# Attention loop in batch slots, with separate score banks and shift rows written by ScalarE

### What does this kernel compute?

```python
def xattn(query, key, value, mask, Wq, Wk, Wv, Wo):        # G=4, Hpg=4, dh=32
    Q = (query @ Wq).reshape(b, q_len, G, Hpg, dh) / math.sqrt(dh)
    K = (key @ Wk).reshape(b, kv_len, G, dh)
    V = (value @ Wv).reshape(b, kv_len, G, dh)
    scores = jnp.einsum('bqghd,bkgd->bghqk', Q, K) + m * rel[None, None, None]
    scores = jnp.where(mask[:, None, None, None, :], scores, neg)
    w = jax.nn.softmax(scores, axis=-1)
    out = jnp.einsum('bghqk,bkgd->bqghd', w, V).reshape(b, q_len, G * Hpg * dh)
    return out @ Wo

x = x + xattn(_layernorm(x), ctx, ctx, mask, Wq, Wk, Wv, Wo)
x = x + ffn(_layernorm(x), w_gate, w_up, w_down, ln_weight)
```

### What was edited?

Loops are reordered on all engines by one function `slot(b)` for each. Scores by query use banks 0 and 1, scores by key banks 2 and 3. The shift row becomes four rows, one per head of a group, which ScalarE writes into the stack straight from PSUM, multiplied by 1 or 0 (`shift_pick`); the transfer for it is gone. The bias and shift rows of the stacks lie in DRAM beside keys and queries, so that one transfer loads a whole stack for two groups. The denominators of the four heads are put on different partitions, inverted by one reciprocal of 100 columns, stored to DRAM and loaded spread over the partitions. The output bank is copied to SBUF before it is multiplied.

```diff
+    k_d = nc.dram_tensor("k_scratch", [B, GROUPS, ROWS, KP], F32).ap()
+    q_d = nc.dram_tensor("q_scratch", [B, GROUPS, ROWS, QCOL], F32).ap()
+    r_d = nc.dram_tensor("r_scratch", [2, P, S], F32).ap()
...
+        sq_bank = banks[:, 0:2, :]
+        st_bank = banks[:, 2:4, :]
...  (SyncE)
             def store_q(g):
...
-                for n, part in enumerate((q_hi, q_lo)):
-                    sp.dma_start(q_d[g, n, :, :, :].rearrange("p b q -> p (b q)"), ...
+                for a, part in enumerate((q_hi, q_hi, q_lo)):
+                    for n in range(QG):
+                        b = g * QG + n
+                        sp.dma_start(q_d[b, :, a * DH:(a + 1) * DH, :], ...
...
+            def load_queries(b, h):
...
+                after(sp, s["st_ready"], exps_before(b - 2, h, NT))
+                sp.dma_start(q_st[0:ROWS, b % 2, 2 * h:2 * h + 2, :].bitcast(F32),
+                             q_d[b, 2 * h:2 * h + 2, :, :].rearrange("g a q -> a g q"))...
             def store_keys(b):
-                for n, (part, ready) in enumerate(((k_hi, "kh_saved"), (k_lo, "kl_saved"))):
+                for a, (part, ready) in enumerate(((k_hi, "kh_saved"), (k_lo, "kl_saved"), (k_hi, "kh_saved"))):
...
+            def load_keys(b, h):
+                if h == 0:
+                    sp.wait_ge(s[f"k_out{b % 2}"], 48 * (b // 2 + 1))
+                after(sp, s["st_ready"], exps_before(b - 2, h, NT))
+                sp.dma_start(k_st[0:ROWS, b % 2, 2 * h:2 * h + 2, :].bitcast(F32), ...
+            def store_inverse(b):
+                sp.wait_ge(s["inv_ok"], b + 1)
+                sp.dma_start(r_d[b % 2, :, :], r_sb[:]).then_inc(s["r_out"], 16)
+            def load_inverse(b):
+                sp.wait_ge(s["r_out"], 16 * (b + 1))
+                after(sp, s["norm_done"], b)
+                for g in range(GROUPS):
+                    rows = r_d[b % 2, g * DH:(g + 1) * DH, :].rearrange("(h e) q -> e h q", h=HPG)[0:1, :, :]
+                    sp.dma_start(rden[g * DH:(g + 1) * DH, :, :], rows.broadcast_to([DH, HPG, S])...
+            for b in range(B + 2):
+                if b + 3 < B:
+                    load_ctx(b + 3)
+                if b + 1 < B:
+                    load_queries(b + 1, 0)
+                    store_keys(b + 1)
+                    load_keys(b + 1, 0)
+                    load_queries(b + 1, 1)
+                    load_keys(b + 1, 1)
+                if b > 1:
+                    store_inverse(b - 2)
+                    load_inverse(b - 2)
...  (TensorE)
             def denominators(b):
-                for g in range(GROUPS):
-                    last = nc.tensor.matmul(den_bank[DH * g:DH * (g + 1), 0:QCOL], ones[0:TILE_N[0], 0:DH],
-                                            psum2[0:TILE_N[0], g * QCOL:(g + 1) * QCOL], start=True, stop=True)
+                for n in range(HPG):
+                    for g in range(GROUPS):
+                        last = nc.tensor.matmul(den_bank[DH * g:DH * (g + 1), 0:S], head_rows[0:TILE_N[0], n, :],
+                                                psum2[0:TILE_N[0], g * QCOL + n * S:g * QCOL + (n + 1) * S], ...
+            def slot(b):
                 scores_by_query(b, 0, 0)
+                scores_by_key(b - 1, 0, 1)
+                project_k(b + 1, 0)
+                transpose_shift(b - 1, 1)
+                project_k(b + 1, 1)
                 scores_by_query(b, 0, 1)
+                scores_by_key(b - 1, 0, 2)
+                project_k(b + 1, 2)
+                project_k(b + 1, 3)
                 scores_by_query(b, 0, 2)
+                project_v(b + 1, 0)
+                scores_by_key(b - 1, 1, 0)
+                project_v(b + 1, 1)
                 scores_by_query(b, 0, 3)
+                project_v(b + 1, 2)
+                scores_by_key(b - 1, 1, 1)
+                project_v(b + 1, 3)
+                scores_by_query(b, 1, 0)
                 transpose_shift(b, 0)
+                denominators(b - 2)
+                ctx_transpose(b + 2, 0)
                 scores_by_query(b, 1, 1)
+                scores_by_key(b - 1, 1, 2)
+                weigh_values(b - 1, 0)
+                ctx_transpose(b + 2, 1)
+                scores_by_query(b, 1, 2)
                 scores_by_key(b, 0, 0)
+                ctx_transpose(b + 2, 2)
+                weigh_values(b - 1, 1)
                 scores_by_query(b, 1, 3)
+                ctx_transpose(b + 2, 3)
+                weigh_values(b - 1, 2)
+                transpose_v(b + 1)
...  (ScalarE)
-            def save_shift(b, h):
-                nc.scalar.copy(shift_sb[0:2 * HPG, h, :], work(0)[0:2 * HPG, 0:S]).then_inc(s["shift_saved"], 1)
-                nc.scalar.dma_start(q_st[SHIFT_AT:ST_ROWS, b % 2, 2 * h:2 * h + 2, :]...
+            def put_shift(b, h):
+                for r in range(HPG):
+                    nc.scalar.activation(q_st[SHIFT_AT:AUG_AT, b % 2, 2 * h:2 * h + 2, r * S:(r + 1) * S],
+                                         work(h)[SHIFT_AT:AUG_AT, 0:2 * S].rearrange("p (g q) -> p g q", g=2),
+                                         ACT.Copy, scale=shift_pick[SHIFT_AT:AUG_AT, r:r + 1])...
+            def save_out(b):
+                nc.scalar.copy(o_sb[:, b % 2, :], o_bank[:, 0:QCOL]).then_inc(s["o_saved"], 1)
...  (VectorE)
-            def invert(b, n):
-                nc.vector.reciprocal(rden[:, n, :], den_bank[:, n * S:(n + 1) * S]).then_inc(s["inv_ok"], 1)
+            def invert(b):
+                nc.vector.reciprocal(r_sb[:], den_bank[:, 0:S]).then_inc(s["inv_ok"], 1)
+            def slot(b):
+                split_ctx(b + 1, 3)
+                maxima(b, 0, 0)
+                maxima(b, 0, 1)
+                normalise_out(b - 3)
+                maxima(b, 0, 2)
+                split_keys(b + 1)
+                maxima(b, 0, 3)
+                maxima(b, 1, 0)
+                invert(b - 2)
+                maxima(b, 1, 1)
+                split_ctx(b + 2, 0)
+                maxima(b, 1, 2)
+                split_ctx(b + 2, 1)
+                split_ctx(b + 2, 2)
+                maxima(b, 1, 3)
```

More of the change, by code:

```diff
@@ L38 @@
 AUG = 3
-AUG_AT = 96
+SHIFT_AT = 96
+AUG_AT = SHIFT_AT + HPG
 SLOPE_AT = AUG_AT + 2
-SHIFT_AT = AUG_AT + 5
-SQ_ROWS = SHIFT_AT
-ST_ROWS = SHIFT_AT + 1
+ROWS = AUG_AT + 2 + AUG
 QG = 4
@@ L316, in _ @@
                 if i == 3:
[L317 to L323, removed]
+                    sp.wait_ge(s["q_add_out"], 16 * GROUPS)
+                    sp.dma_start(q_d[:, :, AUG_AT:ROWS, :].rearrange("b g a q -> b g (a q)"),
+                                 q_add_s.rearrange("g a q -> g (a q)").unsqueeze(0)
+                                 .broadcast_to([B, GROUPS, (2 + AUG) * QCOL])).then_inc(s["q_add_in"], 16)
             for j in range(B):
@@ L329, in _ @@
             store_q(NG - 1)
[L332 to L339, removed]
+            def load_queries(b, h):
+                g = b // QG
+                if h == 0:
+                    sp.wait_ge(s[f"qd_in{g % 2}"], 16 * 3 * QG * (g // 2 + 1))
+                after(sp, s["st_ready"], exps_before(b - 2, h, NT))
+                sp.dma_start(q_st[0:ROWS, b % 2, 2 * h:2 * h + 2, :].bitcast(F32),
+                             q_d[b, 2 * h:2 * h + 2, :, :].rearrange("g a q -> a g q")).then_inc(s[f"qk_in{h}{b % 2}"], 16)
@@ new lines, in store_inverse @@
+            def store_inverse(b):
[4 more added lines that the diff above has]
+                after(sp, s["norm_done"], b)
+                for g in range(GROUPS):
+                    rows = r_d[b % 2, g * DH:(g + 1) * DH, :].rearrange("(h e) q -> e h q", h=HPG)[0:1, :, :]
+                    sp.dma_start(rden[g * DH:(g + 1) * DH, :, :], rows.broadcast_to([DH, HPG, S])
+                                 ).then_inc(s["r_in"], 16)
@@ L360, in _ @@
+            sp.wait_ge(s["split_hi"], SPLITS)
+            sp.wait_ge(s["split_lo"], SPLITS)
+            sp.wait_ge(s["aug_in"], 16 * AUG_DMAS)
+            sp.wait_ge(s["q_add_in"], 16)
+            load_queries(0, 0)
+            load_queries(0, 1)
             store_keys(0)
-            load_keys(0)
+            load_keys(0, 0)
+            load_keys(0, 1)
             load_ctx(2)
[L363 to L367, removed]
+            for b in range(B + 2):
@@ L479, in ctx_transpose @@
             def ctx_transpose(b, c):
+                if b >= B:
+                    return
                 if c == 0:
                     pe.wait_ge(s[f"ctx_in{b % 2}"], 48 * (b // 2 + 1))
[L482 to L487, removed]
+                if c < 2 and b == 0:
+                    pe.wait_ge(s["xl_saved"], B)
+                elif c == 0 and b == 1:
+                    pe.wait_ge(s["v_saved"], 2)
+                elif c == 1 and b == 1:
+                    pe.wait_ge(s["kl_saved"], 1)
+                elif c == 0:
+                    pe.wait_ge(s["vt_saved"], b)
                 elif c == 1:
-                    after(pe, s["v_saved"], 2 * b)
```

(175 more changed lines are left out.)

207 lines of the change are left out of this document (90 added, 117 removed).

### What did one profiled run look like?

How to read it: one execution, slowest core, us unless ns; L and a number is a source line. 1 busy time by engine, 2 the same in 40 slices (tenths; PEclk the granted TensorE clock), 3 DMA queues, 4 the chain that set the end, 5 groups by cost and what they waited for, 6 DMA issues and landing times.

```text
span 1244.8 us, 17297 instructions
## 1 busy us (share of the span) xinstructions
PE 1061.4 (85%) x5874; PEld 645.4 (52%) x5874; DVE 868.6 (70%) x1565; ACT 603.6 (48%) x1014; POOL 444.3 (36%) x407
## 2 busy tenths in 40 slices
PE   3657996989999999989999986689999999999986
PEld 2447995655665566655665552234444444444432
DVE  4556753677777777767777774288877788777783
ACT  4765542444444444444444542145555455555454
POOL 0003310343444434343444443143333343433431
PEclk9667998899999999999999996699999999999997
DMA  9603666455445554455445542000011110111100
GB/s 320 212 2 106 209 249 174 114 137 148 124 118 132 149 139 120 126 138 144 117 124 137 150 110 77 8 26 19 33 35 34 34 35 18 34 35 34 35 18 17
DMA packets 72959, 124.23 MB, mean 100 GB/s; under 512 B 9064, under 2 KB 43368, under 8 KB 72744
## 3 DMA queue, kind: packets, MB, share of 16 engines
q1 hardware_dynamic: 71848, 122.93, 35.2%
q10 hardware_dynamic: 1024, 0.21, 0.1%
HBM read 91.20 MB, written 31.69 MB: 99 GB/s over the span
## 4 chain that ended last, share of the span: by engine, by line
PE 33%; DVE 26%; issue 15%; DMA 14%; ACT 9%; POOL 4%; SPq 0%; ACTq 0%; DVEq 0%; POOLq 0%
DMA q_st<-shift_sb 10%; PE banks L536 6%; PE banks L562 6%; PE banks L500 5%; DVE h_sb L1345 5%; DVE neg_max L1227 3%; DVE xm_sb L1309 3%; PE banks L573 3%; PE banks L464 3%; ACT probs L861 3%; POOL hw_sb L1052 2%; DVE sc L1353 2%; PE banks L493 2%; DMA x_sb<-in_x_dram 2%; PE banks L583 2%
## 5 line engine op out<-in xcount | busy, mean ns | idle before, releaser
L1227 DVE TENSOR_REDUCE neg_max<-banks 100x2 f32<-100x724 f32 x256 | 233.6, 913 | 126.7 <-PE banks L536 126.5
L1019 POOL TENSOR_TENSOR psum<-probs 128x800 f32<-128x800 f32 x64 | 120.9, 1890 | 333.7 <-ACT probs L861 333.7
L861 ACT ACTIVATE probs<-banks 128x800 f32<-128x800 f32 (+1 forms) x192 | 160.6, 837 | 89.1 <-PE banks L562 89.0
L1052 POOL TENSOR_TENSOR hw_sb<-h_sb,lnw_sb 128x512 f32<-128x512 f32 x100 | 127.2, 1272 | 209.3 <-DVE h_sb L1345 206.2
L536 PE MATMUL banks<-k_st,q_st 101*100 101x362 f32 x512 | 144.6, 364 | 34.0 <-ACT probs L861 24.6
L562 PE MATMUL banks<-q_st,k_st 102*128 102x400 f32 (+1 forms) x384 | 116.4, 385 | 21.4 <-DMA q_st<-shift_sb 18.3
L1023 POOL TENSOR_TENSOR psum<-psum,probs 128x800 f32<-128x800 f32 x64 | 121.5, 1899 | 9.2
L536 PEld LDWEIGHTS banks<-k_st,q_st 101*100 101x100 f32 x512 | 73.0, 170 | 90.3 <-issue 44.4
L692 PE MATMUL banks<-gate_t,xq_t 128*128 128x512 bf16 x400 | 103.7, 382 | 17.5 <-DVE h_sb L1345 15.6
L933 ACT ACTIVATE sq_sb<-h_sb 128x1024 bf16<-128x1024 f32 x50 | 52.9, 1058 | 118.8 <-DVE h_sb L1345 118.8
L1233 DVE RECIPROCAL rden<-banks 128x100 f32<-128x100 f32 x128 | 98.5, 773 | 10.3 <-PE banks L583 10.3
(11 more groups left out here) (137 smaller groups left out, 1911.8 us busy)
## 6 DMA issues: line engine op xcount, KB each, us to landing
q_st<-q_scratch SPq DMA_DIRECT2D x96, 200.0 KB, 3.6
k_st<-k_scratch SPq DMA_DIRECT2D x96, 181.0 KB
ctx_sb<-in_ctx_dram SPq DMA_DIRECT2D x64, 256.0 KB, 5.1
ctx_sb<-in_ctx_dram SPq DMA_DIRECT2D x32, 210.0 KB, 5.5
x_sb<-in_x_dram SPq DMA_DIRECT2D x32, 200.0 KB
q_scratch<-q_hi SPq DMA_DIRECT2D x8, 800.0 KB, 4.6
q_scratch<-q_lo SPq DMA_DIRECT2D x8, 800.0 KB, 6.3
xr_sb<-in_x_dram SPq DMA_DIRECT2D x25, 256.0 KB, 2.9
```

What stands on the lines that cost most here:

```text
L861: nc.scalar.activation(probs[0:k, t, 2 * h * QCOL:2 * (h + 1) * QCOL].rearrange("p (g q) -> p g q", g=2), score[0:k, 2 * h:2 * h + 2, 0:QC ...
L1019: nc.gpsimd.tensor_tensor(psum2[0:TILE_N[0], part], probs[0:TILE_N[0], 0, part], probs[0:TILE_N[0], 1, part], ALU.add).then_inc(s["psum_ha ...
L1052: nc.gpsimd.tensor_tensor(hw_sb[:, part], h_sb[:, k % 2, part], lnw_sb[:, part], ALU.mult).then_inc(s["f_hw"], 1)
L1227: nc.vector.tensor_reduce(neg_max[0:S, h, :, r], score[0:S, 2 * h:2 * h + 2, 0:KP], AX_X, ALU.max, negate=True).then_inc(s["max_done"], 1)
```

### How fast was the old version?

| | |
|---|---|
| median of 3 runs | 1245.61 us (1245.18 to 1246.13) |
| the profiled execution's own time | 1246.6 us |
| its span | 1244.8 us |
| TensorE busy, share of the span | 1061.4 us, 85% |
| VectorE busy | 868.6 us, 70% |
| ScalarE busy | 603.6 us, 48% |
| GpSimd busy | 444.3 us, 36% |
| `DMA q_st<-shift_sb` in the chain that ended last | 10% |

### Did it help?

The kernel now needs 20.5% more time.

The changed kernel takes 1501.27 us (median of 4 runs, 1499.63 to 1506.58), beside 1245.87 us for the kernel before (4 runs); the ratio is 1.2054, with a 95% interval of 1.202 to 1.2088. The profiled execution has a span of 1497.8 us, against 1244.8 us.

What follows compares the result with a forecast made beforehand. The tensor engine was taken to bound the attention loop: 1.1 us plus 0.5 less 0.8 gives 0.8 us a batch, 25 us over 31 batches; losses of 5 and 2 leave 18, hence 1227 us, between 1198 and 1258.

Steps and rivals of the forecast that it cites:

- query stores in twelve pieces cost perhaps 2 us more: Query stores to DRAM, outside the loop's gain: issuing them in twelve pieces was put at perhaps 2 us lost.
- the loads should still land within the slot: Attention loop: keys stored three times and loaded as whole stacks half by half should still arrive within the slot.
- the strongest way to a slower kernel: Attention loop: key store and load start later, landing after the next first scores want them; 0.5 us per batch beyond the gain.
- The 1260 us given for that case: Kernel time if the key trip lands late, with the same losses; slower had a chance of 0.30 overall.
- the losses of 5 and 2 us: Outside the loop's gain: 5 us for a pipeline longer by a slot, perhaps 2 us for query stores in twelve pieces.
- counted the trip only once, at the end: End of the longer pipeline: a trip through DRAM, an estimated 5 us lost, like the 3.99 us round trip.
- a gain of 25 us over the loop: Attention loop: 0.8 us a batch won, 25 us over 31 batches.
- not 0.6 us: Tensor engine in the loop: sixteen short denominator matmuls instead of four long ones, estimated 0.6 us more.
- rise by 0.8 us a batch: Tensor engine in the loop: added work of 0.6 us for denominators and 0.2 us for two more shift transposes.
- TensorE's idle time: Attention loop: about 1.6 us of a batch is idle on the tensor engine, which a new order can win.
- not about 214: ScalarE in the loop: eight small shift operations, each near the 214 ns of the old copy.
- not 5: End of the kernel: a pipeline longer by a slot with a trip through DRAM, an estimated 5 us lost.

### Why was the prediction wrong?

Forecast were 1227 us and a faster kernel; measured were 1501.27 us, slower by 20.5%.

**The main cause: stores to DRAM on a quarter of the DMA engines.** To have a whole stack in one load, the change laid keys and queries out as (batch, group, row, column). A store of 128 partitions into it has 4 groups as the destination's outermost dimension, and then about 4 of 16 engines work: from 130 to 200 us, in the query stage, the DMA share was 0.29 at 95 GB/s, where the kernel before had 0.63 at 222, and while the queue issued nothing but these stores a median of 4 packets was in flight. Cutting each store by the 32 rows of a group instead, with number, size and bytes unchanged, took the query stage from 386.3 to 250.2 us and the kernel from 1501.27 to 1367.08 us. With 2 groups outermost it went the other way, to a share of 0.16, 54 GB/s, 2 packets in flight and 1711.35 us, while the same number of stores with 32 rows outermost took 1383.06 us. The Trainium skill's page "DMA: Bandwidth & Descriptors", in the section "Why a DMA increments its semaphore by 16 and not by 1", says that a transfer runs on the largest number of engines, up to 16, that divides the slowest dimension above 1 of both sides. By that rule the stores with 4 groups, 2 groups and 32 rows outermost have 4, 2 and 16 engines, and the trace agrees: over stretches in which the queue issued nothing else, 4, 2 and 15 packets were in flight in the median, at DMA shares of 0.27, 0.13 and 0.87.

**The step that failed first: "query stores in twelve pieces cost perhaps 2 us more".** No working stands behind the 2 us, and the prediction didn't ask how a piece is spread over the engines. Even at the 0.32 to 0.46 us for which an issue held the queue in the kernel before, twelve stores instead of two in each of eight groups come to an estimated 26 to 37 us of the queue. Measured: 180.6 us more ahead of the loop, 136 of them by the spread. The remaining 45 us came with twelve stores, half as many bytes again and rows of 1600 bytes instead of 6400; 24 stores instead of twelve added only 12 us, so number alone is a small part, but these causes weren't separated further.

**The step that failed in the loop: "the loads should still land within the slot".** The prediction did name a late key trip as the strongest way to a slower kernel, and that place was right. Its reason, a trip that starts later in the slot, and its size, 0.5 us per batch, were off: the store itself was slow. The last of a batch's three key stores landed after 8.0 to 8.6 us, at a DMA share of 0.26, against 2.3 us for a store before, and a slot took 20.2 us where the chain was followed, instead of 17.4. The 1260 us given for that case also miss the losses of 5 and 2 us that it was to share: 0.5 us over 31 batches and these make 1268. With key stores cut by rows as well, and the two high parts stored first, the loop fell from 626.0 to 538.0 us and the kernel from 1367.08 to 1275.35 us. Query and key stores together are thus 226 of the 255 us lost.

**What the prediction overlooked: the queue's order closes a circle.** The reciprocals' store and loads stand behind the key transfers in the same in-order queue, and VectorE multiplied the output ahead of the key split that the next key store waits for. With query stores cut by rows and this trip moved off the chain, the loop took 595.3 us instead of 626.0; with the key stores cut as well, 516.0 instead of 538.0. The forecast counted the trip only once, at the end.

**What held: without the slow stores and the circle, the new loop saves time.** The forecast was a gain of 25 us over the loop. With the stores cut by rows and the trip moved the loop takes 516.0 us, 49 us less than before. The working fits less well than the direction. Sixteen short denominator matmuls took 0.89 us where four long ones took 0.88, so nothing more and not 0.6 us. TensorE's time did not rise by 0.8 us a batch: busy for 141.15 of 150 us at 16.2 us a slot, it needed an estimated 15.2 us a batch, against 15.8 before (136.15 of 150 at 17.40). So only about half of the gain came out of TensorE's idle time, and where the rest came from no run shows. Nor is it shown that TensorE bounds this loop: the largest part of its chain is the queue issuing key stores, 12% of the span. A shift operation took 409 ns and not about 214, but ScalarE had the room, at 102.86 busy us of 150. The kernel with all of these changes is still at 1256.11 us, 1.2% behind the kernel before, since the stage ahead keeps 43 us and the end 16 us of loss.

**The end cost 15.2 us, not 5.** The changed kernel's chain shows it after the last row maximum, which starts at 1008.8 us: the last denominators wait for GpSimd's sums until 1025.88, the reciprocals go through DRAM, and only behind their loads does the same queue issue the weights of the next part, whose transfer ends at 1041.17 us. The matmuls that follow (L690, before L673) start 32.5 us after the last row maximum, where they came 17.3 us after it in the kernel before, so all of the 15.2 us lie here. No run took this apart. First the changed kernel, then the one before:

```profile
1025.88 1.60 PE banks L628 x32
1027.51 0.80 DVE r_sb L1272
1028.32 1.54 DMA r_scratch<-r_sb
...
1031.70 0.38 SPq L412
...
1033.54 7.63 DMA lnw_sb<-in_L_ffn_ln_weight_dram
1041.27 6.14 PE banks L690 x8
```

```profile
771.02 0.93 DVE neg_max L1227
...
788.30 6.31 PE banks L673 x8
```

### What carries over to other kernels?

When a layout in DRAM changes, read both sides of every transfer that touches it, the stores too: a layout that makes the loads whole can leave a store with an outermost dimension of 4, and here that cost more than the loop's new order could win. A DMA share that stands still near a quarter, with the issuing queue busy, was the sign. Waits of two trips in one in-order queue added up here (a loop of 626.0 us with both, 538.0 and 595.3 with one of them mended, 516.0 with both mended), so write down what stands behind each wait before a trip through DRAM is added.

### What did the runs show of the hardware?

- A store with few engines also held the queue that issues it for longer. Twelve stores of 200 KB took 1.65 us each with 4 groups outermost and 0.73 to 0.85 us with 32 rows outermost; stores of 100 KB took 1.8 to 2.2 us with 2 groups and 0.5 us with 32 rows. Stores of 800 KB with 128 rows of 6400 bytes took 0.32 to 0.46 us in the kernel before. Why the issue waits is not shown.
- The rate followed the outermost dimension in proportion at the small end: 47 GB/s with 2, 94 with 4 and 239 with 32, each over a stretch in which the queue issued only such stores.
- While TensorE starved, its granted clock fell with it: 0.68 on average from 130 to 200 us in the changed kernel, between its two levels of 1.2 and 2.4 GHz, and 1.00, the upper level, in the same stretch before. What was left of its work ran slower as well: the query projection's matmuls of `xt_hi` with `wq_hi` took 403 ns on average there and 361 ns before.
